# Feed-forward of a transformer block: output products two steps behind, closing work in other places, last batch closed in two halves, weights fetched in three pieces

### What is the reference?

```python
# L2, after attention; _swiglu(h) = silu(h @ gate_w.T) * (h @ hidden_w.T) @ out_w.T + out_b
f_alpha = (t @ ffn_alpha_w.T)[:, None, :]
x = x + f_alpha * _swiglu(_ada_rmsnorm(x, t, ffn_gamma_w, ffn_beta_w), gate_w, hidden_w, out_w, out_b)
# L3
mean = jnp.mean(input, axis=-1, keepdims=True)
var = jnp.mean(jnp.square(input - mean), axis=-1, keepdims=True)
out = (input - mean) * jax.lax.rsqrt(var + EPS) * weight + bias
tar_bias = jnp.tanh(convInfo @ lin_w.T + lin_b)[:, None, :]
return (out + tar_bias) * weight + bias
```

### Which lines change?

The three weights are fetched at steps 2, 7 and 10 of the last attention turn, where before all three were fetched at step 4. Their splitting into high and low parts moves from steps 9 to 12 to steps 11 to 13. The output product runs two steps behind the hidden product, with four buffers in place of two. The output bias is added to the residual ahead of time (`xb`), and VectorE adds the output product straight from PSUM (`x4`), where before ScalarE first wrote it to `y`. The next batch is normalised in steps 2, 4 and 5, where before it was in steps 4, 5 and 6. ScalarE loads one table that holds logarithm and exponential before it waits for the variance. The last batch is closed in two halves of 256 tokens, each with its own store.

```diff
-        p_hi = [at(f"p_hi{i}", [P, L], F32R) for i in range(2)]
-        p_lo = [at(f"p_lo{i}", [P, L], F32R) for i in range(2)]
-        y = at("y", [P, KD, L])
+        p_hi = [at(f"p_hi{i}", [P, L], F32R) for i in range(4)]
+        p_lo = [at(f"p_lo{i}", [P, L], F32R) for i in range(4)]
...
+        stat = (av_ps, misc)
+        halves = [(hh, slice(hh * L // 2, (hh + 1) * L // 2)) for hh in range(2)]
+
+        def both(ap):
+
+            return ap.unsqueeze(1).broadcast_to([P, KD, ap.shape[1]])
 
...
-            def load_ffn_weights():
-
-                wait(sp, "v_ps", 2 * NB)
-                for par in range(2):
-                    sp.wait_ge(S[f"qk{par}_out"], 16 * 2 * STORES * NB)
-                wait(sp, "t", KD * NB)
-                for n, w in enumerate(ffn_weights):
-                    sp.dma_start(raw_w[n][:].rearrange("p (k n) -> p k n", n=w.shape[1]),
-                                 w.rearrange("(k p) n -> p k n", p=P)).then_inc(ffn_loaded[n], 16)
+            def load_ffn_weights(n):
+
+                if n == 0:
+                    wait(sp, "v_ps", 2 * NB)
+                    for par in range(2):
+                        sp.wait_ge(S[f"qk{par}_out"], 16 * 2 * STORES * NB)
+                    wait(sp, "t", KD * NB)
+                w = ffn_weights[n]
+                sp.dma_start(raw_w[n][:].rearrange("p (k n) -> p k n", n=w.shape[1]),
+                             w.rearrange("(k p) n -> p k n", p=P)).then_inc(ffn_loaded[n], 16)
 
             opening(step)(0, NH - 1)
             for turn in iterations(sp):
                 for i in range(NH):
                     step(*turn, i)
-                    if i == 4 and isinstance(turn[0], int) and turn[0] == NB:
-                        load_ffn_weights()
+                    if i in (2, 7, 10) and isinstance(turn[0], int) and turn[0] == NB:
+                        load_ffn_weights((2, 7, 10).index(i))
...
-            sp.wait_ge(F["stored"], 16 * NB)
+            for hh, cs in halves:
+                sp.wait_ge(F["fin"], KD * (NB + hh))
+                sp.dma_start(outT[NB - 1].rearrange("(k p) t -> p k t", p=P)[:, :, cs], xres[:, NB - 1, :, cs]) \
+                    .then_inc(F["stored"], 16)
+            sp.wait_ge(F["stored"], 16 * (NB + 1))
...
                     if isinstance(b, int) and (b, f) in ACT_LAST:
+                        if ACT_LAST[b, f] in (5, 15):
+                            nc.scalar.preload_act_table_set("natural_log_exp_and_others")
                         step(*ending, ACT_LAST[b, f])
+                    if f == 4 and ends:
+                        wait_ffn(act, "d", b)
+                        nc.scalar.activation(fsq[:], d[:], ACT.Square).then_inc(F["sq"], 1)
                     if makes:
                         wait_ffn(act, "pf", n + 1)
-                        wait_ffn(act, "out_step", n - 1)
-                        nc.scalar.activation(p_hi[f % 2][:], p_f, ACT.Copy).then_inc(F["p_hi"], 1)
-                    if f == 0 and ends:
-
-                        wait_ffn(act, "out_step", n)
+                        wait_ffn(act, "out_step", n - 3)
+                        nc.scalar.activation(p_hi[f % 4][:], p_f, ACT.Copy).then_inc(F["p_hi"], 1)
+                    if f == 2 and makes:
+
                         for k in range(KD):
-                            nc.scalar.activation(y[:, k], fout_ps[k], ACT.Identity,
-                                                 scale=cv[:, C_AF, k, bass.ds(b - 1, 1)],
-                                                 bias=afob[:, k, bass.ds(b - 1, 1)]).then_inc(F["y"], 1)
+                            wait_ffn(act, "t", KD * b + k + 1)
+                            nc.scalar.activation(x_of(b, k), x_of(b, k), ACT.Identity,
+                                                 bias=afob[:, k, bass.ds(b, 1)]).then_inc(F["xb"], 1)
                     if f == 4 and ends:
-                        wait_ffn(act, "d", KD * b)
-                        nc.scalar.activation(fsq[:], d[:], ACT.Square).then_inc(F["sq"], 1)
-                    if f == 5 and ends:
+                        if not (isinstance(b, int) and b == 1):
+                            nc.scalar.preload_act_table_set("natural_log_exp_and_others")
                         wait_ffn(act, "var", b)
-                        nc.scalar.activation(rstd[:], av_ps[:], ACT.Ln, bias=eps5[:]).then_inc(F["ln"], 1)
+                        nc.scalar.activation(rstd, av_ps[:], ACT.Ln, bias=eps5[:]).then_inc(F["ln"], 1)
                         wait_ffn(act, "ln", b)
-                        nc.scalar.activation(rstd[:], rstd[:], ACT.Exp, scale=-0.5).then_inc(F["rstd"], 1)
+                        nc.scalar.activation(rstd, rstd, ACT.Exp, scale=-0.5).then_inc(F["rstd"], 1)
                     if f == 7 and ends:
+                        wait_ffn(act, "e", b)
                         for k in range(KD):
-                            wait_ffn(act, "e", KD * (b - 1) + k + 1)
                             nc.scalar.activation(x_of(b - 1, k), d[:, k], ACT.Identity, scale=w2[:, k:k + 1],
                                                  bias=c3[:, k, bass.ds(b - 1, 1)]).then_inc(F["fin"], 1)
...
+            for hh, cs in halves:
+                wait_ffn(act, "d", NB + hh)
+                nc.scalar.activation(fsq[:, :, cs], d[:, :, cs], ACT.Square).then_inc(F["sq"], 1)
+            nc.scalar.preload_act_table_set("natural_log_exp_and_others")
+            for hh, cs in halves:
+                wait_ffn(act, "var", NB + hh)
+                nc.scalar.activation(rstd[:, cs], stat[hh][:, cs], ACT.Ln, bias=eps5[:]).then_inc(F["ln"], 1)
+                wait_ffn(act, "ln", NB + hh)
+                nc.scalar.activation(rstd[:, cs], rstd[:, cs], ACT.Exp, scale=-0.5).then_inc(F["rstd"], 1)
+            for hh, cs in halves:
+                wait_ffn(act, "e", NB + hh)
...
-                        if i in (9, 10, 11, 12):
-                            split_weights(i - 9)
-                        if i == 13:
+                        for n in {11: (0, 1), 12: (2,), 13: (3,)}.get(i, ()):
+                            split_weights(n)
+                        if i == 14:
                             wait(dve, "st_ready", 2 * (NH * (NB - 1) + GH * 3))
                             wait(dve, "vaug", KT * NB)
                             normalise(0, 0, 0)
-                        if i == 14:
...
-                        nc.vector.tensor_tensor(p_lo[f % 2][:], p_f, p_hi[f % 2][:].bitcast(F32), ALU.subtract) \
+                        nc.vector.tensor_tensor(p_lo[f % 4][:], p_f, p_hi[f % 4][:].bitcast(F32), ALU.subtract) \
                             .then_inc(F["p_lo"], 1)
                     if f == 1 and ends:
 
-                        wait_ffn(dve, "y", KD * b)
-                        nc.vector.tensor_tensor(x_all(b - 1), x_all(b - 1), y[:], ALU.add).then_inc(F["x4"], 1)
-                        wait_ffn(dve, "x4", b)
-                        nc.vector.tensor_tensor(xsum[:], x_of(b - 1, 0), x_of(b - 1, 1), ALU.add) \
+                        wait_ffn(dve, "out_step", KF * b)
+                        for k in range(KD):
+                            wait_ffn(dve, "xb", KD * (b - 1) + k + 1)
+                            nc.vector.scalar_tensor_tensor(out=x_of(b - 1, k), in0=fout_ps[k],
+                                                           scalar=cv[:, C_AF, k, bass.ds(b - 1, 1)],
+                                                           in1=x_of(b - 1, k), op0=ALU.mult, op1=ALU.add) \
+                                .then_inc(F["x4"], 1)
+                    if f == 2 and ends:
+                        wait_ffn(dve, "x4", KD * b)
+                        nc.vector.tensor_tensor(xsum, x_of(b - 1, 0), x_of(b - 1, 1), ALU.add) \
                             .then_inc(F["xsum"], 1)
                     if f == 3 and ends:
                         wait_ffn(dve, "mean", b)
-                        for k in range(KD):
-                            nc.vector.tensor_tensor(d[:, k], x_of(b - 1, k), av_ps[:], ALU.subtract) \
-                                .then_inc(F["d"], 1)
+                        nc.vector.tensor_tensor(d[:], x_all(b - 1), both(av_ps[:]), ALU.subtract).then_inc(F["d"], 1)
                     if f == 4 and ends:
                         wait_ffn(dve, "sq", b)
-                        nc.vector.tensor_tensor(xsum[:], fsq[:, 0], fsq[:, 1], ALU.add).then_inc(F["sqsum"], 1)
+                        nc.vector.tensor_tensor(xsum, fsq[:, 0], fsq[:, 1], ALU.add).then_inc(F["sqsum"], 1)
                     if f == 6 and ends:
                         wait_ffn(dve, "rstd", b)
-                        for k in range(KD):
-                            nc.vector.tensor_tensor(d[:, k], d[:, k], rstd[:], ALU.mult).then_inc(F["e"], 1)
-                    if makes and f in (4, 5, 6) and not (isinstance(b, int) and b == NB - 1):
-                        normalise(b + 1, 1 - par, f - 4)
```

(98 more changed lines are left out.)

### What did one profiled run look like?

The page is one execution under the profiler, slowest core; times in us unless marked ns, Lnnn a source line. Parts: engine busy times, 40 slices in busy tenths (PEclk is TensorE's granted clock), DMA queues, the critical chain, the costliest instruction groups (busy, mean ns, idle before and its releaser), DMA issues.

```text
span 1162.3 us, 16250 instructions
## 1 busy us (share of the span) xinstructions
PE 1063.4 (91%) x5282; PEld 641.8 (55%) x5282; DVE 738.1 (64%) x1196; ACT 666.8 (57%) x891; POOL 173.2 (15%) x204
## 2 busy tenths in 40 slices
PE   4879999999789899999999999996999999999994
PEld 3657677777444343434444343432377778777772
DVE  3746666787567767777777777776445455555543
ACT  4463334463247777777787877665543645455444
POOL 0000001120131223233333332111101000000000
PEclk9789999999959899999999999998599999999997
DMA  9624522002414363544545354534010000000000
GB/s 312 266 86 159 199 87 87 1 1 82 111 47 150 72 175 74 160 89 151 111 122 137 96 138 100 160 73 137 10 30 1 19 1 19 18 18 18 1 19 36
DMA packets 63304, 103.85 MB, mean 89 GB/s; under 512 B 18704, under 2 KB 28432, under 8 KB 62224
## 3 DMA queue, kind: packets, MB, share of 16 engines
q1 hardware_dynamic: 60352, 100.49, 29.4%
q10 hardware_dynamic: 2896, 2.64, 0.9%
HBM read 65.81 MB, written 33.03 MB: 85 GB/s over the span
## 4 chain that ended last, share of the span: by engine, by line
PE 66%; DVE 12%; issue 8%; ACT 5%; POOL 2%; DMA 1%; SPq 1%; DVEq 0%; POOLq 0%; ACTq 0%
PE st_ps L1533 12%; PE st_ps L1420 7%; PE val_ps L1297 7%; PE gate_ps L1297 7%; PE mx_ps L1533 7%; DVE mx L1083 6%; PE av_ps L1410 6%; PE misc_ps L1352 4%; PE misc_ps L1450 3%; PE mx_ps L1365 3%; PE misc_ps L1437 3%; PE y_ps L1307 2%; DVE stage L1093 1%; PE misc_ps L1441 1%; PE gen_ps L1335 1%
## 5 line engine op out<-in xcount | busy, mean ns | idle before, releaser
L1083 DVE TENSOR_REDUCE mx<-mx_ps 128x1 f32<-128x512 f32 x512 | 330.2, 685 | 137.1 <-PE mx_ps L1365 136.9
L1365 PE MATMUL mx_ps<-kring,qring 48*128 48x512 f32 x512 | 211.8, 480 | 13.8 <-DVE mx L1083 10.2
L1420 PE MATMUL st_ps<-qring,kring 50*128 50x512 f32 x512 | 195.4, 464 | 17.1 <-ACT shared L842 7.1
L1420 PEld LDWEIGHTS st_ps<-qring,kring 50*128 50x128 f32 x512 | 81.0, 193 | 175.0 <-issue 114.9
L842 ACT ACTIVATE pbuf<-st_ps 128x1024 f32<-128x1024 f32 x128 | 129.6, 1023 | 53.9 <-PE st_ps L1420 51.6
L842 ACT ACTIVATE shared<-st_ps 128x1024 f32<-128x1024 f32 x128 | 129.1, 1024 | 46.9 <-PE st_ps L1420 45.3
L1365 PEld LDWEIGHTS mx_ps<-kring,qring 48*128 48x128 f32 x512 | 89.3, 192 | 54.0 <-DVE mx L1083 50.3
L1233 DVE TENSOR_TENSOR shared<-st_ps,shared 128x512 f32<-128x512 f32 x64 | 44.2, 690 | 96.9 <-PE st_ps L1533 62.3
L946 ACT ACTIVATE p_hi<-shared 128x512 fp32r<-128x512 f32 x64 | 40.5, 632 | 99.1 <-DVE shared L1233 99.1
L1132 DVE SCALAR_TENSOR_TENSOR h<-val_ps,r,gelu 128x1024 f32<-128x1024 f32 x32 | 41.1, 1284 | 61.0 <-PE val_ps L1297 61.0
L1237 DVE TENSOR_TENSOR p_lo<-shared,p_hi 128x512 fp32r<-128x512 f32 x64 | 47.3, 739 | 48.5 <-ACT p_hi L946 48.5
(11 more groups left out here) (202 smaller groups left out, 2086.2 us busy)
## 6 DMA issues: line engine op xcount, KB each, us to landing
chunk<-in_gen_w SPq DMA_DIRECT2D x8, 2048.0 KB, 8.8
qring<-q_parts SPq DMA_DIRECT2D x64, 192.0 KB, 3.5
kring<-k_parts SPq DMA_DIRECT2D x64, 192.0 KB, 4.6
q_parts<-stage SPq DMA_DIRECT2D x16, 512.0 KB, 2.8
k_parts<-stage SPq DMA_DIRECT2D x16, 512.0 KB, 2.8
xres<-in_xT SPq DMA_DIRECT2D x8, 512.0 KB, 10.5
shared<-in_x SPq DMA_DIRECT2D x8, 512.0 KB, 9.9
q_parts<-stage SPq DMA_DIRECT2D x16, 256.0 KB, 3.0
```

The lines of the kernel that those rows point to most:

```text
L1083: nc.vector.tensor_reduce(mx[h // GH % 2][:, col:col + 1], mx_ps[qt % 2][:], AX, ALU.max).then_inc(S["mx_free"], 1)
L1365: nc.tensor.matmul(mx_ps[qt % 2][:], qring[r:r + QROWS, h // GH, h % GH // 2, qt * P:(qt + 1) * P], kring[r:r + QROWS, h // GH, h % GH // ...
L1420: ins = nc.tensor.matmul(st_ps[half][:, kt % 2], kring[r:r + SROWS, g, i % GH // 2, kt * P:(kt + 1) * P], qring[r:r + SROWS, g, i % GH // ...
```

### What were the times without the change?

| what | value |
|---|---|
| median of 3 runs | 1163.73 us (1163.27 to 1164.36) |
| profiled execution, time | 1164.16 us |
| profiled execution, span | 1162.3 us |
| TensorE matmuls, busy | 1063.4 us, 91% of the span |
| VectorE, busy | 738.1 us, 64% |
| ScalarE, busy | 666.8 us, 57% |
| mean granted TensorE clock | 0.951 |

### What was predicted before the run?

The prediction took the kernel to be bound by TensorE, with three leaks. Its terms, 5 + 10 + 12 + 5.5 = 32.5 us, gave 1131 us, with 1118 to 1149 us as the range.

### Did it help?

The edit saved 2.6% of the run time.

The changed kernel takes 1132.95 us (median of 4 runs, 1130.43 to 1137.4) against 1163.9 us before: a ratio of 0.9739 with a 95% interval of 0.9706 to 0.9771, so 2.6% faster. The profiled execution has a span of 1132.0 us against 1162.3 us, 30.3 us less.

What follows compares the result with a forecast made beforehand.

Steps and rivals of the forecast that it cites:

- The 12 us for the feed-forward's waits: Feed-forward: distance of two steps, vector add from PSUM and earlier normalising remove nearly all of TensorE's 9.2 and 4.6 us waits: 12 us.
- The 5 us for the pause: Last attention batch: weights loaded in three pieces remove TensorE's 5.2 us wait for the maxima's rows, counted as 5 us.
- The 10 us for the clock: Last attention batch: with the pause gone, the low granted clock behind it (0.67, then 0.74) recovers, counted as 10 us.
- The 5.5 us for the tail: Tail of 18.6 us: overlapping halves and one preloaded table for both functions bring it to 13 us, a gain of 5.5 us.
- The way to a slower kernel: Pauses return at each weight piece, clock down longer, and closing work blocks TensorE at every batch: about 1170 us; slower 0.04.

### Why was the prediction right, and where its sum was off?

The forecast was 1131 us, from 5 us for a pause in the last attention turn, 10 us for the clock behind it, 12 us of waits in the feed-forward and 5.5 us in the tail. 1132.95 us were measured. The total was right by luck: the two largest terms were wrong and cancelled. With the 1.5 us that the clock gave back in place of 10 us, the prediction's own other terms would have made about 1140 us.

**The main cause.** TensorE hardly waits in the feed-forward any more, which takes 285.7 us instead of 303.4 us: 17.7 of the 30.3 us. Its idle time there fell from 13.9 to 1.4 us. It takes two edits together: the output product two steps behind the hidden product, and the normalisation of the next batch in steps 2, 4 and 5 instead of 4, 5 and 6. Once per batch ScalarE waits for the variance, takes logarithm and exponential and loads SiLU's table again, and the low half of that step's hidden product, which VectorE makes from ScalarE's result, is begun only 4.7 us after the logarithm. An output product two steps behind doesn't need it yet. Then TensorE reaches the next batch sooner, and only the early normalisation has that batch's low half ready by then: it is begun 5.4 us behind the same logarithm instead of 9.3 us.

With the output product one step behind again TensorE waited 14.5 us for low halves of the hidden product, and the stretch took 305.5 us (the kernel 1150.99 us, ratio to the kernel before 0.988). With the normalisation late again it waited 10.5 us for the next batch's low half, and the stretch took 299.3 us (1145.0 us, ratio 0.9839). With both put back the waits were the 14.5 us of the first, and the stretch took 303.9 us (1152.66 us, ratio 0.9923). So the gain is there only when both are. The other edits in the feed-forward, VectorE's addition from PSUM and the table loaded ahead of the variance, stood in all these kernels; whether the two would do without them was not tried.

**The 12 us for the feed-forward's waits.** The mechanism was right in the main: that the distance of two steps, VectorE's addition from PSUM and the early normalisation would together remove nearly all of 13.8 us of waits. The size was low: 17.7 us. The idle time that went is 12.5 us, as forecast. The sum had no term for what a wait costs in busy time, 5.2 us more: by an estimate from the timeline about 0.27 us at each of 15 waits, where the stream of matmuls runs out and starts again, and 1.7 us at a clock of 0.66 behind the longest wait. No part of the gain can be put down to the addition from PSUM alone: with it kept, but the other two put back, the stretch was as long as before.

**The 5 us for the pause.** Right. TensorE's wait of 5.2 us in the last attention turn for the maxima's rows, which stood behind 3 MB of weights on the same queue, is gone; with the weights put back as one block it returned at 5.3 us, and the kernel took 1139.49 us.

**The 10 us for the clock.** This step failed. The prediction put the whole low-clock stretch from 800 to 860 us down to that pause. But the kernel before had a second pause of 3.5 us behind the first, where TensorE waits for ScalarE, ScalarE for a GpSimd multiplication of 2.79 us, and that for GpSimd's splitting of the maxima; and a third of 1.1 us, for GpSimd, that ends at 835.5 us. The change left both, the second at 3.7 us, and the clock behind each reads 0.50 as before. About 1.5 us came back, the short stretch between the first two pauses.

That a pause here brings the clock down was shown by another kernel: with 18 useless matmuls in the second pause the clock stayed at 1.00 for 14 us behind it, up to the third, and the kernel took 1127.82 us. The first gate product came 7.7 us earlier relative to the work before it than in the changed kernel's trace, and 3.9 us earlier than in the best of three further executions of the same instructions without the useless matmuls. With GpSimd's multiplication moved ahead of the splitting the pause only shortened to 1.8 us and the clock still fell; that kernel took 1128.53 us.

**The 5.5 us for the tail.** Right: 18.6 us became 12.4 us. The two halves of the last batch overlap on the engines, and the table load of 1.28 us that stood between logarithm and exponential is gone, while the one that is left lies beside a matrix product. How the 6.1 us divide between these two was not tried.

**The way to a slower kernel,** that each piece of weights would stop another transfer that is waited for, did not come: the first piece landed 6.3 us after its issue, and ScalarE took the denominators at 790.25 us, 0.7 us earlier than before, without waiting for them. Nor did the closing work in its new places stop TensorE at every batch: in the whole feed-forward it waited for it once, 1.0 us.

### What carries over to other kernels?

Where one engine has a late step in every round, give its consumer a distance that spans the lateness, and look at the same time at whether the next round's input is ready when the consumer gets there sooner: here one edit alone brought 4 us, the other none, and both 17.7 us. Before a low clock is charged to one pause, list every pause in the stretch; taking away the first of three gave back only what lay between it and the second. And count for a wait more than its idle time: here the waits held 13.8 us, and 17.7 us came back. A large transfer that shares a queue with small ones on the path is cut into pieces and put where no small one follows soon.

### What did the runs show of the hardware that was not expected?

A pause of 1.8 us was enough to find TensorE at the lower clock behind it: 0.50 from 805 us, in the kernel with GpSimd's multiplication moved ahead (1128.53 us), as behind 3.7 us in the changed kernel. The length of a pause does not tell by itself. In the attention turn of the changed kernel the clock fell from 1.00 to 0.50 behind a wait of 1.1 us that ended at 829.05 us; in the feed-forward of the kernel with the output product one step behind again (1150.99 us) it read 1.00 from 1018 to 1026 us, around a wait of 1.4 us.

How long the clock stays low differs between executions of the same instructions. In the changed kernel a window from 815 to 822 us reads 0.50. The kernel with the next batch's normalisation late again (1145.0 us) runs the same program up to there, with the same wait of 3.70 us, and reads 0.99 in that window (busy us and instructions of TensorE, weight load, VectorE, ScalarE and GpSimd, then granted clock, DMA share, GB/s):

```profile
803.00:808.00 5.00, 1.30 (x4) 0.50 (x2) 3.14 (x1) 2.88 (x3) 3.83 (x2) 0.68 0.05 10
808.00:815.00 7.00, 7.00 (x19) 2.97 (x18) 0.80 (x2) 2.54 (x3) 0.57 (x1) 0.50 0.27 67
815.00:822.00 7.00, 7.00 (x40) 2.62 (x39) 5.21 (x7) 4.25 (x5) 0.00 (x0) 0.99 0.37 125
```

There the first gate product came at 829.9 us instead of 833.9 us. In two more kernels with this program up to there it came at 831.4 us (output product one step behind again) and 833.2 us (both put back). That is a spread of 4 us without any edit, while the changed kernel's own times run from 1130.43 to 1137.4 us; whether it is all of that spread was not tried.
